# An expert layer's last group of tokens: another route to its tiles, and later finishes

**Trace summary.** The page is one execution under the profiler, slowest core; times in us unless marked ns, Lnnn a source line. Parts: engine busy times, 40 slices in busy tenths (PEclk is TensorE's granted clock), DMA queues, the critical chain, the costliest instruction groups (busy, mean ns, idle before and its releaser), DMA issues.

```text
span 324.6 us, 7284 instructions
## 1 busy us (share of the span) xinstructions
PE 247.6 (76%) x2319; PEld 167.3 (52%) x2319; DVE 244.1 (75%) x670; ACT 187.5 (58%) x408; POOL 166.3 (51%) x349
## 2 busy tenths in 40 slices
PE   1567658686687866688799999799899978579960
PEld 1234425455455546354455556455555768479860
DVE  4996879989879797477457577859988778728881
ACT  3224598898977996545664765555556433325410
POOL 2315567656755566612384157566143254735674
PEclk9996699999988999559999999999999997979995
DMA  4799950000000000000000000010015254446600
GB/s 143 206 333 336 336 154 2 1 0 2 0 0 1 4 0 2 0 0 0 2 2 0 6 2 1 6 64 2 2 71 163 68 159 124 150 115 197 178 25 22
DMA packets 22011, 23.37 MB, mean 72 GB/s; under 512 B 1841, under 2 KB 18638, under 8 KB 21974
## 3 DMA queue, kind: packets, MB, share of 16 engines
q1 hardware_dynamic: 20598, 19.72, 21.3%
q0 software_dynamic: 1376, 3.18, 2.8%
HBM read 10.80 MB, written 12.29 MB: 71 GB/s over the span
## 4 chain that ended last, share of the span: by engine, by line
PE 32%; DVE 31%; POOL 15%; issue 11%; SPq 3%; DMA 3%; ACT 3%; DVEq 1%; POOLq 1%; ACTq 0%
PE scores L818 7%; POOL ln_tmp L488 6%; PE bank L867 6%; DVE pair_st L1296 5%; DVE early L1290 5%; DVE mneg L1414 3%; PE bank L675 2%; PE scores L966 2%; PE scores L834 2%; DVE early L360 2%; DVE sums L1422 1%; PE scores L701 1%; PE bank L981 1%; PE bank L771 1%; PE scores L838 1%
## 5 line engine op out<-in xcount | busy, mean ns | idle before, releaser
L1414 DVE TENSOR_REDUCE mneg<-scores 128x8 bf16<-128x1024 f32 x32 | 38.9, 1219 | 27.7 <-PE scores L818 27.7
L1150 ACT ACTIVATE probs<-scores 128x1024 f32<-128x1024 f32 x32 | 33.0, 1030 | 29.6 <-PE scores L838 29.5
L1290 DVE TENSOR_TENSOR_SCAN early<-a_both,bank 128x512 f32<-128x512 f32 x32 | 38.8, 1212 | 4.7 <-issue 4.4
L463 POOL TENSOR_SCALAR a_both<-early 128x508 f32<-128x508 f32 x32 | 19.7, 614 | 33.1 <-ACT early L1046 29.2
L675 PE MATMUL bank<-ident,early 128*128 128x128 f32 x136 | 24.7, 313 | 8.1 <-DVE early L360 3.5
L714 PE MATMUL scores<-ident,early 128*128 128x128 f32 x64 | 15.9, 313 | 17.5 <-DVE early L1308 16.5
L590 POOL DMA_INDIRECT sorted_rows<-pay,place x16 | 16.2, 1011 | 21.4 <-DVE place L1472 17.9
L488 POOL TENSOR_TENSOR ln_tmp<-ln_tmp,minus_half 128x8 f32<-128x8 f32 x16 | 26.4, 1649 | 1.3
L1046 ACT ACTIVATE early<-scores,gate_wT 128x512 f32<-128x512 f32 x28 | 20.0, 713 | 9.1 <-PE scores L696 3.5
L1056 ACT ACTIVATE early<-bank,pair_co 128x128 f32<-128x128 f32 x64 | 24.4, 487 | 0.7 <-POOLq L496 0.7
L1220 ACT ACTIVATE h_fwd<-scores,b_at 128x128 f32<-128x128 f32 x47 | 14.2, 364 | 18.2 <-PE scores L966 18.2
(11 more groups left out here) (240 smaller groups left out, 694.3 us busy)
## 6 DMA issues: line engine op xcount, KB each, us to landing
sorted_rows<-blank SPq DMA_DIRECT2D x1, 8710.0 KB, 32.7
w_of<-in_L_ffn_W_dram SPq DMA_DIRECT2D x19, 256.0 KB, 3.0
late<-sorted_rows SPq DMA_DIRECT2D x15, 130.0 KB, 2.4
x_rows<-in_x_dram SPq DMA_DIRECT2D x4, 256.0 KB, 3.2
w_s<-in_L_ffn_W_dram SPq DMA_DIRECT2D x4, 256.0 KB, 4.1
x_rows<-sorted_rows SPq DMA_DIRECT2D x4, 130.0 KB, 2.4
ctx_rows<-in_ctx_dram SPq DMA_DIRECT2D x1, 256.0 KB, 3.4
ctx_rows<-in_L_ffn_b_dram SPq DMA_DIRECT2D x1, 256.0 KB, 32.5
```

Of the source, the lines that this page charges most:

```text
L463: pool.tensor_scalar(a_buf[d][:, (k // 2) % 2, :, keep], tiles(keep_buf[:, i, :])[:, :, keep], CLAMP_HI, CLAMP_LO, ALU.min, ALU.max).then_ ...
L1150: act.activation(probs[:, n % 2, :, :].rearrange("p (i h j) q -> p h i j q", i=2, j=4)[:, h], exp_banks, ACT.Exp, scale=SCALE).then_inc(s[ ...
L1290: dve.tensor_tensor_scan(out_s, a, b, 0.0, ALU.mult, ALU.add).then_inc(s["s_ready"], 1)
L1414: dve.tensor_reduce(mneg[:, n % 2, h::2, 0:4], high_banks if max_at(n, h) else low_banks, AX.X, ALU.max, negate=True).then_inc(s["mx_r"], 1)
```

**Old kernel.**

| | us |
|---|---|
| three runs | 328.56, 326.45, 328.97 |
| median | 328.56 |
| span of the profiled execution | 324.6 |
| busy PE / DVE / ACT / POOL in it | 247.6 / 244.1 / 187.5 / 166.3 |

**Task.**

```python
x = x + _L0_ffn_ref(_layernorm(x, axis=-1), ...)

def _L0_ffn_ref(src, ...):
    q, k, v = ...                                   # 16 heads of 8
    probs = jax.nn.softmax(scores, axis=-1)
    attn = jnp.einsum('bhqk,bkhd->bqhd', probs, v).reshape(B, T, D_MODEL)
    attn = attn @ Wo + bo
    x = _layer_norm(src + attn, ln1_g, ln1_b)
    keys = (x @ router_w + router_b)[..., 0]
    expert_idx = jnp.remainder(jnp.floor(keys).astype(jnp.int32), N_EXPERTS)   # 4 experts
    for e in range(N_EXPERTS):
        h = jax.nn.relu(x @ W1[e] + b1[e])          # 128 -> 512
        y = h @ W2[e] + b2[e]                       # 512 -> 128
        ff_out = ff_out + jnp.where((expert_idx == e)[..., None], y, 0.0)
    return _layer_norm(x + ff_out, ln2_g, ln2_b)
```

**Modification.** For the last group only, the projection goes in two parts (three tiles, one tile) to two PSUM banks, the residual rows and their mean and variance are computed for each part, the inverse root takes two instructions on GpSimd, and the key is derived from it. The group's four scatters stand in a row ahead of the first spread. VectorE takes group 2's residual and dot product into the attention loop, its places ahead of the product for attention tile 14 and its steering ahead of that for tile 15, and gives the last group its place behind the last of them. The turn of the last maxima on TensorE comes one step later. The accumulators go from four to eight, and the finished tiles lag by FINISH_BEHIND. TensorE and ScalarE take the turn of tile 9 (the first of the last phase) behind the output of tile 8 on TensorE's side; one load of W1 is placed behind two loads of rows in each phase; the relus of tiles 0 to 4 all go to ScalarE, three of four in tiles 5 to 8, two in the last ten (before: three in tiles 0 to 8, two in the last ten).

```diff
+ACC_BUFS = 8
+FINISH_BEHIND = (6, 6, 6, 5, 4, 3) + (2,) * 13
+LAST_PARTS = ((0, TPC - 1), (TPC - 1, TPC))
...
-            return 3 if i < first_slot[-2] else 2
+            return FC - phase_of(i)
...
+        acc = space[:, 512:1536].rearrange("p (i c) -> p i c", i=ACC_BUFS)
...
-                tile_w1(begin + 1)
                 for g in range(PHASES[b - 1][0] + 1 if b else 0, PHASES[b][0] + 1):
                     sp.wait_ge(scattered[g], 16 * TPC)
-                for i in range(begin, begin + 3):
-                    tile_rows(i)
+                tile_rows(begin)
+                tile_rows(begin + 1)
+                tile_w1(begin + 1)
+                tile_rows(begin + 2)
...
-            coefficients(6, 1)
+
+            pool.wait_ge(s["last_mv_r"], len(LAST_PARTS))
+            pool.tensor_scalar(last_var[:, :], last_mv[:, :, 1], EPS, 1.0, ALU.add, ALU.mult).then_inc(s["last_p"], 1)
+            pool.wait_ge(s["last_p"], 1)
+            pool.tensor_tensor(last_rs[:, :], last_var[:, :], minus_half[:, 0:TPC], ALU.pow).then_inc(s["last_rs_r"], 1)
+            scatter_rows(NG - 1)
...
-            for p in range(PAIRS_OF_TILES):
-                if p == 1:
-                    scatter_rows(NG - 1, 0, 2)
+            spread(0)
+            for p in range(1, PAIRS_OF_TILES):
                 spread(p)
                 if p == 1:
-                    scatter_rows(NG - 1, 2, 4)
-                if p == 1:
                     put(0)
-                if p >= 1:
-                    put(2 * p - 1)
-                    put(2 * p)
+                put(2 * p - 1)
+                put(2 * p)
...
-            def project(g):
-                pe.wait_ge(s["att_r"], TPC * (g + 1))
+            def project(g, first=0, end=TPC, dst=bank[5]):
+                pe.wait_ge(s["att_r"], TPC * g + end)
                 wait(pe, "place_r", g)
-                for t in range(TPC):
-                    last = pe.matmul(bank[5][:, t * P:(t + 1) * P], att[:, g % 2, t * P:(t + 1) * P], wo_s[:, :],
+                for t in range(first, end):
+                    last = pe.matmul(dst[:, t * P:(t + 1) * P], att[:, g % 2, t * P:(t + 1) * P], wo_s[:, :],
                                      start=True, stop=True)
...
-                turn_shift(n)
+                if n < NT - 1:
+                    turn_shift(n)
...
             step(2 * NT)
+            turn_shift(NT - 1)
             weighted(NT - 3, 1)
             turn_tile(0)
             step(2 * NT + 1)
             weighted(NT - 2, 0)
             turn_tile(1)
             step(2 * NT + 2)
+            ranks(NG - 2)
             weighted(NT - 2, 1)
             choose(0)
             hidden(0)
-            ranks(NG - 2)
             weighted(NT - 1, 0)
             weighted(NT - 1, 1)
+            project(NG - 1, *LAST_PARTS[0], last_banks[0])
+            last_start = first_slot[-2]
             for i in range(NS):
-                if i + 2 < NS:
+                if i + 1 == last_start:
+                    output(i)
+                    turn_tile(i + 1)
+                if i + 2 < NS and i + 2 != last_start:
                     turn_tile(i + 2)
                 if i + 1 < NS:
                     choose(i + 1)
                     hidden(i + 1)
                 if i == 0:
-                    project(NG - 1)
-                output(i)
+                    project(NG - 1, *LAST_PARTS[1], last_banks[1])
+                if i + 1 != last_start:
+                    output(i)
                 if i == 2:
                     ranks(NG - 1)
...
+            def last_rows(ch, part):
+
+                first, end = LAST_PARTS[part]
+                at = slice(first, end)
+                dve.wait_ge(s["wo_p"], NG + part)
+                dve.wait_ge(s["xnb_r"], NG)
+                dve.wait_ge(s["x1b_r"], NG)
+                dve.wait_ge(s["xn_r"], NG)
+                dve.tensor_tensor(x1[:, at, :], tiles(last_banks[part][:, :])[:, at, :], xnb[:, (NG - 1) % 2, at, :],
+                                  ALU.add).then_inc(s["r1_r"], 1)
+                dve.wait_ge(s["r1_r"], NG + part)
+                for t in range(first, end):
+                    last = dve.bn_stats(last_st[:, t, :], x1[:, t, :])
+                ch.then(last)
+                for t in range(first, end):
+                    last = dve.bn_aggr(last_mv[:, t, :], last_st[:, t, :])
+                last.then_inc(s["last_mv_r"], 1)
+
+            def last_route(ch):
+
+                dve.wait_ge(s["last_rs_r"], 1)
+                ch.then(dve.tensor_tensor(key[:, :], key0[:, :], last_rs[:, :], ALU.mult))
+                ch.mark(dve.tensor_scalar(key0[:, :], key[:, :], rw_bc[:, P + 1:P + 2], None, ALU.add))
+                ch.then(dve.tensor_scalar(ki[:, :], key[:, :], rw_bc[:, P + 1:P + 2], None, ALU.add))
+                expert_of(ch, NG - 1, key0)
+
+            def finish_last():
+
+                for t in range(TPC):
+                    last = dve.tensor_scalar(pay[:, TPC * (NG - 1) + t, 0:P], x1[:, t, :], last_mv[:, t, 0:1],
+                                             last_rs[:, t:t + 1], ALU.subtract, ALU.mult)
+                last.then_inc(s["xh1_r"], 1)
+
...
-                if t == 3 and 1 <= g < NG - 1:
+                if t == 3 and g >= 1:
                     first = first_norm(g - 1, FIRST_NORM[g - 1])
...
-            first = first_norm(NG - 2, FIRST_NORM[NG - 2])
             attended(ch, NT - 3)
-            dot(NG - 2)
             route(ch, NG - 2)
+            finish_first(NG - 2, first)
+            places(ch, NG - 2)
             attended(ch, NT - 2)
-            finish_first(NG - 2, first)
+            steered(NG - 2)
...
             dve.wait_ge(s["b1_r"], 1)
-            for i in range(-1, NS + 2):
-                if i + 1 in first_slot[:-1]:
+            attended(ch, NT - 1)
+            last_rows(ch, 0)
+            last_rows(ch, 1)
+            choose(0)
+            choose(1)
+            dot(NG - 1, x1)
+            dve.wait_ge(s["dots_r"], 2 * NG)
+            dve.wait_ge(s["last_mv_r"], len(LAST_PARTS))
+            ch.then(dve.scalar_tensor_tensor(out=key0[:, :], in0=last_mv[:, :, 0], scalar=neg_c1[:, :], in1=dots[:, :],
+                                             op0=ALU.mult, op1=ALU.add))
+            done = 0
+            for i in range(NS):
+                if i == 1:
+                    last_route(ch)
+                    finish_last()
+                    places(ch, NG - 1)
+                if i + 1 in first_slot[1:-1]:
                     dve.wait_ge(s["steer_r"], phase_of(i + 1) + 1)
                     choose(i + 1)
+                if i + 1 == first_slot[-2]:
+                    gathered(ch, i)
                 if i + 1 < NS:
                     relu(i + 1)
-                if i == -1:
-                    places(ch, NG - 2)
-                    attended(ch, NT - 1)
-                    steered(NG - 2)
-                if i == 0:
-                    first = first_norm(NG - 1, FIRST_NORM[NG - 1])
-                    dot(NG - 1)
-                if i == 1:
-                    route(ch, NG - 1)
-                if i == 2:
-                    finish_first(NG - 1, first)
-                    places(ch, NG - 1)
                 if i + 2 < NS and i + 2 not in first_slot:
                     choose(i + 2)
-                if 0 <= i < NS:
+                if i + 1 != first_slot[-2]:
                     gathered(ch, i)
-                if 0 <= i - 2:
-                    finished(ch, i - 2)
+                while done < NS and done + FINISH_BEHIND[done] <= i:
+                    finished(ch, done)
+                    done += 1
                 if i == 3:
                     steered(NG - 1)
+            for i in range(done, NS):
+                finished(ch, i)
```

More of the change, by code:

```diff
@@ L180, in build @@
         norm_tmp = sb("norm_tmp", [P, 4, TPC])
+        last_st, last_mv = sb("last_st", [P, TPC, 6]), sb("last_mv", [P, TPC, 2])
+        last_var, last_rs, neg_c1 = sb("last_var", [P, TPC]), sb("last_rs", [P, TPC]), sb("neg_c1", [P, 1])
+        ranks_at = bank[5]
+        last_banks = (bank[5], bank[1])
         REGION = NT * P
@@ L227, in act_chunks, with dve_relus @@
         def act_chunks(i):
-            return 3 if i < first_slot[-2] else 2
+            return FC - phase_of(i)
+        def dve_relus(i):
+            return max(i - first_slot[1] + 1, 0)
         def hidden_half(i, c):
@@ L239, in build @@
         xs = space[:, 0:512].rearrange("p (i c) -> p i c", i=4)
[L240 to L243, removed]
+        acc = space[:, 512:1536].rearrange("p (i c) -> p i c", i=ACC_BUFS)
+        acc_st = space[:, 1536:1584].rearrange("p (i c) -> p i c", i=ACC_BUFS)
+        acc_mv = space[:, 1584:1600].rearrange("p (k i c) -> p k i c", k=ACC_BUFS // 2, i=2)
+        acc_var, acc_rs = space[:, 1600:1602], space[:, 1602:1610].rearrange("p (k i) -> p k i", k=ACC_BUFS // 2)
         names = """x_in0 x_in1 x_in2 x_in3 ctx_in vec_in fw_in fb_in rw_in attw_in bc_in b2_in w2_in out_done
```

(41 more changed lines are left out.)

**Estimate beforehand.** The route to tile 9 was taken to bound the last 70 us; starting its hidden layer 8 us earlier, less about 0.5 us in attention and 2.7 us behind tile 9, gave net 4.8 off 328.56: 323.8 us, range 319.0 to 327.5.

**Effect.** Change in run time: +0.7%.

| | before | after |
|---|---|---|
| median of 20 runs each, us | 328.58 | 330.55 |
| ratio, 95% interval | | 1.007 [1.005, 1.0091] |
| span of the profiled execution, us | 324.6 | 328.9 |

The account below looks back on a forecast made before the run.

Parts of the forecast that it names:

- The last group's places were to stand 3.3 us earlier: VectorE's route after attention: steering moved ahead, split projection and two-link root bring places from 271.85 to 268.6, about 3.3 us.
- The last scatter was to be issued 4.6 us earlier: GpSimd, last group: four scatters in a row take about 5.2 us instead of 6.46, the last ending near 274, not 278.60.
- Tile 9's hidden product was to start 8 us earlier: TensorE, tile 9: late turn and rows not queued behind a weight load let its hidden layer start near 281.8, not 289.80.
- 0.5 us were to be given back in attention: Attention: the third group's residual and statistics now stand ahead of a maximum, costing about 0.5 us.
- 2.7 us were to be given back behind tile 9: Behind tile 9: VectorE finishes five tiles at once, waiting for GpSimd's roots before tile 10's relu; costs about 2.7 us.
- The way to a slower kernel: Last ten tiles: VectorE-GpSimd knot not loosened, output-write backlog passes whole into the tail, about 331 us; slower by over 1%: 0.05.

**Why the prediction was wrong.**

Main cause of the measured outcome: the lags of the finished tiles. The change gains 3.5 us up to the hidden product of tile 9, and loses 5.4 us by the output product of tile 10, where TensorE idles 6.02 us. With lags that finish at most two tiles in a step, and nothing else altered, the changed kernel took 325.13 us instead of 330.55; the lags put into the kernel before raised it by 6.0 us to 335.02. Where the two kernels are compared below, times are counted from one instruction that both have, TensorE's turn of attention tile 14's maxima; times such as 290.65 are those of the changed kernel's profile.

How the knot ties, in the changed kernel: VectorE's program finishes tiles 2 to 6 between the relus of tiles 9 and 10. Finishing tiles 4 and 6 waits for roots on GpSimd. GpSimd's program has writes of tiles 0 to 2 ahead of the one and 3 and 4 ahead of the other, and each write waits for VectorE's finish of that tile. VectorE waits 2.22 and 2.26 us for the two roots. The Trainium skill, PSUM — Partial Sum Buffer, section Engine vs sequencer instructions, says that the queues of ScalarE, VectorE and GpSimd are strictly first in, first out. The trace agrees: tile 10's hidden product was done at 290.65, and VectorE started its relus at 298.36, behind the five finishes. Taking the two roots ahead of the writes gave 3.5 us back. The 1.9 us that even lags gain beyond that go with the bunch itself: with the roots early, five finishes still stood between the relus of tiles 9 and 10, which were 4.1 us apart, and 1.5 us with even lags.

The forecast was a net gain of 4.8 us, and 2.0 us were lost. Of the 6.8 us between them, 4.0 are made by the start of tile 9's hidden product (8 less 0.5 us forecast, 3.5 measured, with attention's delay in it) and 2.7 in the knot. Step by step:

- **The last group's places were to stand 3.3 us earlier.** The route got shorter by about that much (10.2 us from attention's end instead of 13.3), but attention itself ended 1.66 us later, so the places came 1.4 us earlier.
- **The last scatter was to be issued 4.6 us earlier.** It came 3.0 us earlier. The row of four takes 4.85 us, 5.2 was predicted; the shortfall is the delay in attention again.
- **Tile 9's hidden product was to start 8 us earlier.** This step failed: 3.5 us. The forecast was that TensorE, with tile 9's turn behind tiles 7 and 8, would be through with these two before tile 9's rows come, so that their arrival alone sets the start. The rows did come 4.2 us earlier (load issued at 281.23 and landed 2.0 us later), but TensorE turned them only at 286.58, 3.3 us after that, right behind tile 8's output product (285.59). It had begun the hidden product of tile 7 at 281.35, only 1.2 us earlier than before, and the two hidden and output products of tiles 7 and 8 that still stood ahead of the turn were put at nothing. One thing held it up earlier: it waited 2.28 us ahead of tile 2's output product, instead of 0.99, because VectorE took tile 0's sum (268.43) only after the last group's rows and dot product. The late turn and the load order alone, in the kernel before, brought tile 9 forward by 1.9 us and the time down by 2.0 us. Part of that is the clock, which the prediction did not count on this side either: before, the wait of 2.85 us for tile 9's rows was followed by a granted clock of 0.50 from 287 to 290 us, and with the late turn it stayed at 1.00.
- **0.5 us were to be given back in attention.** Mis-sized: 1.66 us. With the turn, residual and dot product as before, attention still ended 1.2 us late; what stayed there was group 2's ranks and places ahead of the product for tile 14, a term that the prediction put at nothing. The other 0.5 us goes with the moved residual and the late turn together.
- **2.7 us were to be given back behind tile 9, in the wait for the roots ahead of tile 10's relu.** The right place and the right wait, but a size that failed: 5.4 us. The prediction had the roots stand behind scatters and output writes, but not that these writes wait in their turn for finishes that the lags keep back: GpSimd stood idle 5.98 and 3.22 us for them. It left out the clock as well, which comes on top of the 5.4 us: after the stall TensorE was granted 1.2 GHz until about 302 us, and the output product of tile 10 took 2.07 instead of 1.06 us. The Trainium skill, TensorE: Matmul & The Clock Gate, section HAM oscillation — how this bites in real kernels, describes such a cost, a wait after which the next products start at the lower clock. The granted clock of 0.50 at 296 to 302 us agrees.
- **The way to a slower kernel** was named as this knot, with a backlog of output writes that passes into the tail, at 331 us. The knot was there, the backlog was not, and that the time came out there is luck: tiles 11 to 14 followed each other at 2.0 us, faster than the 2.2 us of before, and with the roots ahead of the writes the same work on GpSimd was through 3.2 us sooner.

What stays open: how the 3.4 us that the change brings with even lags (325.13 against 328.57 us) divides between the shorter route, the late turn with its load order, and the other split of the relus, which was not run alone. The late turn and load order alone brought 2.0 us, with an interval of 0.9879 to 0.9962, so that the rest's share is not settled.

**What to carry to other kernels.**

Where two engines feed each other and each runs its program in order, write down both orders side by side before a lag is lengthened: a bunch of catch-up work is harmless only if none of it waits for an engine that waits for an earlier item of the same bunch. A gain upstream is only worth what the next stall leaves of it, so read the trace at the next two milestones and not at the first. And two moves may be partners: undoing one of them alone can cost more than both do.

**What was not expected of the hardware.**

With the turn of the last maxima put back to its old place and the moved residual left where the change has it, TensorE waited 1.42 us for the last maximum. From 251.5 to 265 us it was then granted half its clock, though it was busy all that time (11.50 of 11.50 us between 251.5 and 263). The kernel took 7.9 us more than the changed one, of which 6.0 stood by the end of attention, and all four executions show the lower clock (a mean of 0.877 to 0.894 over the run, against 0.904 to 0.923 in the changed kernel). In the changed kernel a wait of 0.97 us at nearly the same place, for an exponential, was followed by no such drop (1.00 from 250 to 258 us); after the idle 6.02 us at tile 10 the half clock lasted, with TensorE at work again, only from 299.2 to about 302. So how long the lower clock holds does not follow from how long the engine stood still before it.
